# A graph layer on one core: the transposed one-hot built by ScalarE in two operations, Pool's first stage with sixteen early groups

## The edit

`EARLY` goes from 8 to 6, which makes sixteen early groups (64 gathers) of twelve. Their row numbers are loaded by ScalarE's queue, those of the first group on their own. The casts, the diagonal, the addition of `b1` and the clearing of `x_all` leave Pool for ScalarE and VectorE. In the loop each group loads its 512 `dst` numbers to 64 partitions (a broadcast of 2 KB each, 128 KB); ScalarE computes relu(1 - (dst - base - w)^2) in two operations, in place of TensorE's transpose of the one-hot and ScalarE's copy. VectorE's one-hot and its clearing read their constants from a PSUM bank. `dst_win` and `apart` lie in the space of `centred` and `h_cols`. The core of the diff:

```diff
-EARLY = 8
+EARLY = 6
...
-    EARLY_AT = AHEAD + 3
+    EARLY_AT = AHEAD + 1
+    EARLY_REST = EARLY_ROWS % EARLY
...
-        zeros = sb("zeros", [P, P])
+        part = sb("part", [P, 1])
...
+        dst_win = space[0:WIN, 0:UNROLL * GROUP].bitcast(I32).rearrange("w (u e) -> w u e", u=UNROLL)
+        apart = space[0:WIN, UNROLL * GROUP:(UNROLL + 1) * GROUP]
...
+        ps_count, ps_zero = ps_hot[0][:, 0:WIN], ps_hot[0][:, WIN:WIN + 1]
...
@@ sync @@
-            sp.dma_start(early_picks[:, :, :],
-                         src[0:EARLY_GROUPS * EARLY * UNROLL * GROUP].rearrange(
-                             "(s g p k) -> p s g k", s=EARLY_GROUPS, g=EARLY * UNROLL, p=P)[:, :, EARLY * UNROLL - 1, :]
-                         ).then_inc(s_early_picks, 16)
...
+                        sp.wait_ge(s_apart, g - UNROLL + 1)
                     sp.dma_start(edges[:, u, :], group_rows(start_of(i, u))).then_inc(s_edges[u], 16)
+                    start = start_of(i, u)
+                    sp.dma_start(dst_win[:, u, :],
+                                 dst[bass.ds(start, GROUP)].rearrange("(o e) -> o e", o=1).to_broadcast([WIN, GROUP])
+                                 ).then_inc(s_dst_win[u], 16)
...
@@ gpsimd @@
-            pool.memset(x_all[:, BLOCKS - 1:ALL_BLOCKS, :], 0.0).then_inc(s_pad, 1)
...
+            pool.wait_ge(s_first_picks, 16)
+            pool.sem_inc(s_gate_pool, 1)
+            gather_early(0)
             pool.wait_ge(s_early_picks, 16)
-            pool.sem_inc(s_gate_pool, 1)
-            for s in range(EARLY_GROUPS - 3):
+            for s in range(1, EARLY_GROUPS):
                 gather_early(s)
-            pool.wait_ge(s_ids[0], ID_LOADS * 16)
-            for q in range(2):
-                pool.tensor_copy(ids_f[0:ROWS, 0, q, :], ids_i[0:ROWS, 0, q, :]).then_inc(s_cast[0], 1)
-            for s in range(EARLY_GROUPS - 3, EARLY_GROUPS):
-                gather_early(s)
-            pool.wait_ge(s_range, 1)
-            pool.tensor_tensor(diagonal[0:ROWS, :, 0:ROWS],
-                               ident[0:ROWS, 0:ROWS].unsqueeze(1).to_broadcast([ROWS, QUADS, ROWS]),
-                               lowest[0:ROWS, :].unsqueeze(2).to_broadcast([ROWS, QUADS, ROWS]), ALU.mult
-                               ).then_inc(s_diag, 1)
-            pool.wait_ge(s_b_first_kept, 1)
-            pool.wait_ge(s_weights, 80)
-            pool.tensor_tensor(b_first[:, :, :], b_first[:, :, :],
-                               b1_all[:, :].unsqueeze(1).to_broadcast([P, AHEAD, H]), ALU.add
-                               ).then_inc(s_b_first_kept, 1)
...
@@ tensor @@
-                    pe.wait_ge(s_hot, g + 1)
-                    if past(g, 2):
-                        pe.wait_ge(s_hot_cols, g - 1)
-                    for k in range(SUB):
-                        mm = pe.transpose(ps_hot[u % 2][:, k * P:(k + 1) * P], onehot[:, u, k, :], ident[:, :])
-                    mm.then_inc(s_hot_turned, 1)
...
+                    pe.wait_ge(s_hot, g + 1)
...
@@ scalar @@
+            early_src = src[0:EARLY_GROUPS * EARLY * UNROLL * GROUP].rearrange(
+                "(s g p k) -> p s g k", s=EARLY_GROUPS, g=EARLY * UNROLL, p=P)[:, :, EARLY * UNROLL - 1, :]
+            act.dma_start(early_picks[:, 0, :], early_src[:, 0, :]).then_inc(s_first_picks, 16)
+            act.dma_start(early_picks[:, 1:, :], early_src[:, 1:, :]).then_inc(s_early_picks, 16)
...
+                cast_ids(0, (c - CHUNKS + 2) * 2, (c - CHUNKS + 3) * 2)
...
-            act.wait_ge(s_b_first, 1)
-            for k in range(AHEAD):
-                ins = act.activation(b_first[:, k, :], ps_first[k // 4][:, (k % 4) * H:(k % 4 + 1) * H],
-                                     ACT.Copy, scale=scale_all[:, k:k + 1])
-            ins.then_inc(s_b_first_kept, 1)
...
+                    act.wait_ge(s_dst_win[u], (i + 1) * 16)
+                    if past(g, 1):
+                        act.wait_ge(s_hot_cols, g)
+                    act.activation(apart.rearrange("w (k p) -> w k p", k=SUB),
+                                   dst_win[:, u, :].rearrange("w (p k) -> w k p", k=SUB), ACT.Square,
+                                   bias=base_all[0:WIN, bass.ds(g, 1)]).then_inc(s_apart, 1)
                     act.wait_ge(s_edge_turned, g + 1)
                     if past(g, 2):
                         act.wait_ge(s_pre, g - 1)
                     act.activation(edge_cols[:, u % 2, :], ps_edge[u % 2][:, :], ACT.Copy).then_inc(s_edge_cols, 1)
-                    act.wait_ge(s_hot_turned, g + 1)
-                    act.activation(onehot_cols[:, u % 2, :], ps_hot[u % 2][:, :], ACT.Copy).then_inc(s_hot_cols, 1)
+                    act.wait_ge(s_apart, g + 1)
+                    act.activation(onehot_cols[0:WIN, u % 2, :], apart, ACT.Relu, bias=ones[0:WIN, 0:1], scale=-1.0
+                                   ).then_inc(s_hot_cols, 1)
...
@@ vector @@
+            dve.memset(x_all[:, BLOCKS - 1:ALL_BLOCKS, :], 0.0).then_inc(s_pad, 1)
...
+            dve.tensor_tensor(diagonal[0:ROWS, :, 0:ROWS],
+                              ident[0:ROWS, 0:ROWS].unsqueeze(1).to_broadcast([ROWS, QUADS, ROWS]),
+                              lowest[0:ROWS, :].unsqueeze(2).to_broadcast([ROWS, QUADS, ROWS]), ALU.mult
+                              ).then_inc(s_diag, 1)
...
+            for k in range(AHEAD):
+                ins = dve.scalar_tensor_tensor(out=b_first[:, k, :],
+                                               in0=ps_first[k // 4][:, (k % 4) * H:(k % 4 + 1) * H],
+                                               scalar=scale_all[:, k:k + 1], in1=b1_all[:, :],
+                                               op0=ALU.mult, op1=ALU.add)
+            ins.then_inc(s_b_first_kept, 1)
...
-            dve.wait_ge(s_early_raw, EARLY_ROWS * 16)
...
-                        count[:, 0:WIN].unsqueeze(1).to_broadcast([P, SUB, WIN]),
+                        ps_count.unsqueeze(1).to_broadcast([P, SUB, WIN]),
...
-                    dve.tensor_copy(aggr[:, bass.ds((j + AHEAD) * P, P)], zeros[:, :])
+                    dve.tensor_copy(aggr[:, bass.ds((j + AHEAD) * P, P)], ps_zero.to_broadcast([P, P]))
...
+                dve.tensor_copy(ps_count, count[:, 0:WIN])
+                dve.memset(ps_zero, 0.0).then_inc(s_count_kept, 1)
...
+                dve.tensor_scalar(base_all[:, :], base_all[:, :], part[:, 0:1], -1.0, ALU.add, ALU.mult
+                                  ).then_inc(s_rel, 1)
+                dve.wait_ge(s_count_kept, 1)
                 one_hot(0, 0)
                 one_hot(0, 1)
+                dve.wait_ge(s_early_raw, EARLY_ROWS * 16)
```

More of the change, by code:

```diff
@@ L74, in build @@
     assert E % SUB == 0 and FULL_GROUPS == GROUPS - 1 and ID_ROWS == GROUPS + 1 and ROWS <= P
-    assert EARLY_GROUPS * EARLY == ROUNDS - 2 and 3 + SUB < EARLY and EARLY_ROWS % EARLY == 0
+    assert EARLY_GROUPS * EARLY == ROUNDS - 2 and SUB + 1 < EARLY and 0 < EARLY_REST < EARLY - 1
     assert EARLY_AT + EARLY_ROWS <= ALL_BLOCKS - 2 * QUADS * SUB
@@ L116, in build @@
         flag = sb("flag", [1, 1], I32)
-        centred = sb("centred", [P, 2, CHUNK, H])
+        space = sb("space", [P, 4 * CHUNK * H])
+        centred = space[:, 0:2 * CHUNK * H].rearrange("p (a b f) -> p a b f", a=2, b=CHUNK)
+        h_cols = space[:, 2 * CHUNK * H:].rearrange("p (a b n) -> p a b n", a=2, b=CHUNK)
+        dst_win = space[0:WIN, 0:UNROLL * GROUP].bitcast(I32).rearrange("w (u e) -> w u e", u=UNROLL)
+        apart = space[0:WIN, UNROLL * GROUP:(UNROLL + 1) * GROUP]
         mean_all = sb("mean_all", [P, BLOCKS])
-        h_cols = sb("h_cols", [P, 2, CHUNK, P])
         a_out = sb("a_out", [P, 2, CHUNK, H])
@@ L195, in build @@
         s_pad = sem("s_pad")
+        s_count = sem("s_count")
         s_const = sem("s_const")
@@ L231, in build @@
         s_edge_turned = sem("s_edge_turned")
-        s_hot_turned = sem("s_hot_turned")
+        s_dst_win = [sem(f"s_dst_win{u}") for u in range(UNROLL)]
+        s_count_kept = sem("s_count_kept")
+        s_apart = sem("s_apart")
         s_edge_cols = sem("s_edge_cols")
@@ L258, in build @@
         s_out_stored = sem("s_out_stored")
+        s_first_picks = sem("s_first_picks")
         s_early_picks = sem("s_early_picks")
@@ L413, in _ @@
                 sp.wait_ge(s_zero, 1)
+                for par in range(2):
+                    sp.wait_ge(s_a_stored[par], (CHUNKS // 2) * 16)
+                sp.wait_ge(s_b_first, 1)
                 for i in range(3):
@@ L473, in _ @@
                       allow_small_or_imprecise_dtypes=True).then_inc(s_const, 1)
+            pool.iota(part[:, :], pattern=[[0, 1]], base=0, channel_multiplier=1,
+                      allow_small_or_imprecise_dtypes=True).then_inc(s_const, 1)
             pool.memset(eps[:, :], EPS).then_inc(s_const, 1)
-            pool.wait_ge(s_const, 4)
+            pool.wait_ge(s_const, 5)
             pool.affine_select(out=ident[:, :], in_=ident[:, :], compare_op=ALU.not_equal, fill=1.0,
```

(58 more changed lines are left out.)

## The computation

```python
h = jnp.maximum(_layernorm(x, axis=-1), 0.0)
cat = jnp.concatenate((h[src], h[dst], edge_attr), axis=-1)
msg = jax.nn.relu(cat @ W1 + b1)
aggr = jax.ops.segment_sum(msg, dst, num_segments=x.shape[0])
out = x + _layernorm(aggr + h, ln_gamma, ln_beta)
```

## The kernel as it stood

| what | value |
|---|---|
| median of 3 executions | 2000.59 us (1998.44 to 2002.05) |
| the profiled execution: span, first to last instruction | 1998.5 us |
| its own time | not told apart from the three; the lowest, 1998.44 us, is closest to its span |
| PE / DVE / ACT / POOL busy | 84% / 42% / 42% / 75% of the span |
| mean granted TensorE clock | 0.922 of full speed |
| DMA | 252.43 MB, 126 GB/s |
| chain that ended last | POOL 37%, issue 25%, DMA 16%, PE 14% |

### Profiler output for the unedited kernel

The page is one execution under the profiler, slowest core; times in us unless marked ns, Lnnn a source line. Parts: engine busy times, 40 slices in busy tenths (PEclk is TensorE's granted clock), DMA queues, the critical chain, the costliest instruction groups (busy, mean ns, idle before and its releaser), DMA issues.

```text
span 1998.5 us, 51574 instructions
## 1 busy us (share of the span) xinstructions
PE 1675.0 (84%) x13397; PEld 1619.2 (81%) x13397; DVE 847.0 (42%) x2958; ACT 832.9 (42%) x1853; POOL 1501.5 (75%) x1579
## 2 busy tenths in 40 slices
PE   5788889888897888888798788888888888888886
PEld 5688888788887887888787788887888778878786
DVE  7534444444344443444444343343333344334434
ACT  5544444444444444444443343343343334334333
POOL 7777777777777777777777777777777777777775
PEclk9798988898899899899899998999899899999988
DMA  9544444444444444454444444444444444444442
GB/s 267 164 126 120 125 123 125 122 135 114 131 123 122 120 132 125 114 138 121 122 135 111 123 129 117 114 128 122 113 130 115 120 118 130 116 123 125 110 129 74
DMA packets 208223, 252.43 MB, mean 126 GB/s; under 512 B 43789, under 2 KB 132341, under 8 KB 208197
## 3 DMA queue, kind: packets, MB, share of 16 engines
q1 hardware_dynamic: 136756, 139.76, 23.9%
q0 software_dynamic: 50048, 102.60, 20.6%
q10 hardware_dynamic: 21392, 9.77, 1.7%
HBM read 229.38 MB, written 22.59 MB: 126 GB/s over the span
## 4 chain that ended last, share of the span: by engine, by line
POOL 37%; issue 25%; DMA 16%; PE 14%; DVEq 4%; DVE 2%; POOLq 1%; ACT 0%; ACTq 0%; SPq 0%
POOL a_rows L523 34%; DMA a_rows<-table_a,picks 15%; PE ps_pre L683 4%; PE ps_pre L684 4%; DVEq L1209 3%; POOL aggr L486 2%; PE ps_edge L664 2%; PE ps_hot L671 2%; PE ps_sum L694 1%; PE ps_fin L694 1%; DVE msg L1205 1%; POOLq L530 0%; PE ps_sum L701 0%; DVEq L1202 0%; DVE e_norm L1237 0%
## 5 line engine op out<-in xcount | busy, mean ns | idle before, releaser
L523 POOL DMA_INDIRECT a_rows<-table_a,picks x1516 | 1445.1, 953 | 464.5 <-issue 417.8
L906 ACT ACTIVATE msg<-msg 128x512 f32<-128x512 f32 x391 | 246.4, 630 | 1037.8 <-DVE msg L1205 1029.6
L1205 DVE TENSOR_TENSOR msg<-ps_pre,a_rows 128x512 f32<-128x512 f32 x391 | 270.5, 692 | 927.5 <-DMA a_rows<-table_a,picks 643.4
L683 PE MATMUL ps_pre<-w_c,edge_cols 128*128 128x128 f32 x3128 | 650.9, 292 | 0.0
L684 PE MATMUL ps_pre<-b_win,onehot_cols 128*128 128x128 f32 x3128 | 645.3, 290 | 0.0
L683 PEld LDWEIGHTS ps_pre<-w_c,edge_cols 128*128 128x128 f32 x3128 | 522.3, 210 | 0.0
L684 PEld LDWEIGHTS ps_pre<-b_win,onehot_cols 128*128 128x128 f32 x3128 | 517.8, 208 | 0.0
L671 PE MATMUL ps_hot<-ident,onehot 128*128 128x128 f32 x1564 | 262.7, 295 | 11.2 <-DVE onehot L1186 11.2
L694 PE MATMUL ps_sum<-onehot,msg 128*128 128x64 f32 x1568 | 207.3, 276 | 72.4 <-ACT msg L906 69.0
L694 PEld LDWEIGHTS ps_sum<-onehot,msg 128*128 128x128 f32 x1568 | 196.6, 197 | 82.6 <-ACT msg L906 78.4
L664 PE MATMUL ps_edge<-ident,edges 128*128 128x128 f32 x1564 | 259.0, 292 | 1.5 <-ACT dst_f L819 1.4
(11 more groups left out here) (123 smaller groups left out, 1062.8 us busy)
## 6 DMA issues: line engine op xcount, KB each, us to landing
edges<-in_edge_attr SPq DMA_DIRECT2D x391, 256.0 KB
a_rows<-table_a,picks POOLq DMA_INDIRECT x1516
b_win<-table_b SPq DMA_DIRECT2D x391, 32.0 KB
out<-out_rows SPq DMA_DIRECT2D x97, 64.0 KB
table_b<-b_rows ACTq DMA_DIRECT2D x96, 64.0 KB
x_all<-in_x SPq DMA_DIRECT2D x13, 448.0 KB, 5.8
table_a<-a_out SPq DMA_DIRECT2D x13, 448.0 KB, 4.0
table_early<-e_rows ACTq DMA_DIRECT2D x48, 64.0 KB
```

The source lines that it names most:

```text
L523: pool.indirect_dma_start(a_rows[:, u, k, :], None, table_a[:, :], bass.IndirectOffsetOnAxis(ap=picks[:, u, k:k + 1], axis=0),).then_inc(s ...
L683: pe.matmul(to, edge_cols[:, u % 2, k * P:(k + 1) * P], w_c[:, :], start=True, stop=False)
L906: act.activation(msg[:, u % 2, :, :], msg[:, u % 2, :, :], ACT.Relu).then_inc(s_msg, 1)
L1205: dve.tensor_tensor(msg[:, u % 2, :, :].rearrange("p k f -> p (k f)"), ps_pre[u % 2][:, :], a_rows[:, u, :, :].rearrange("p k f -> p (k f) ...
```

## Forecast, written ahead of the run

The prediction took Pool, which issues all 1564 gathers, to bound the kernel. The first stage was to give 8 us and less disturbed gathers perhaps 4, for 1988.5 us, range 1979 to 1996.

## Measured

Faster: a run takes 1.0% less time than it did.

The changed kernel takes 1980.93 us (median of 4, 1980.63 to 1981.28) against 2000.35 us before (median of 4): the ratio is 0.9898, 95% interval 0.9884 to 0.9912, 19.4 us less. The prediction was 1988.5 us, range 1979 to 1996.

What follows compares the result with a forecast made beforehand.

Steps and rivals of the forecast that it cites:

- Pool bounds the kernel, and TensorE and ScalarE are off the path.: In the loop, 1516 gathers with gaps fill 1910 of 1998.5 us; other engines matter only above 5.0 us a group.
- The first stage loses 9.4 us of Pool's time and gives 1.5 back to slower early gathers: Before the loop: 6.4 us of casts, operations and waiting leave Pool, start 3 us earlier; slower gathers cost 1.5; net 8.
- Sixteen gathers move from the loop to the first stage.: The total stays 1564; the sixteen run at the first stage's 1.35 us instead of 1.26, plus 1.5 us.
- Constants in PSUM disturb the gathers less: perhaps 4 us of 14.: In the loop, gathers beside VectorE operations lengthen less if constants come from PSUM; perhaps 4 us of about 14.
- The strongest way to slower, TensorE at its lower clock.: In the loop, TensorE takes 5.6 us a group against 5.0; 60 such groups add 36 us; any slowdown had chance 0.05.

## Review

### Why the prediction was right in the direction and 7.6 us above the measured time

The main cause of the result: Pool, which issues every gather, spends less time in them and between them. About 11 us come from one operand of VectorE's one-hot, the row of counts, which moved from SBUF to PSUM, so that the gathers beside the one-hot are no longer held up. With that operand alone changed, the kernel before went from 2001.08 to 1989.7 us; with the operand alone put back, the changed kernel went from 1980.9 to 1991.7 us. The rest, 8 to 10 us, comes with the packed first stage, in which Pool no longer casts, multiplies, adds or waits, and starts earlier: with it, but with the one-hot's transposes and the SBUF operand back, the kernel took 1991.1 us.

- *Pool bounds the kernel, and TensorE and ScalarE are off the path.* Right. With the transposes put back on TensorE and the packed first stage and the PSUM operands kept, the kernel took 1980.2 us, as with ScalarE's one-hot. The part that names the change, the transposed one-hot in two ScalarE operations, is worth nothing in time.
- *The first stage loses 9.4 us of Pool's time and gives 1.5 back to slower early gathers (those of raw rows, before the table is stored); sum 8.* Right in kind, over-sized by 2.3 us in the changed kernel's trace. Casts, tensor operations and waits went as forecast, 6.4 us. The first gather started 2.0 us earlier (4.66 against 6.61), not 3. The early gathers took 2.6 us more than as many of before and 16 of the loop's, not 1.5. That makes 5.7 us. Single traces are no finer than about 2 us here: with the first stage of before, the loop started at 77.92 us in one kernel and at 79.82 in another. The kernel with the new first stage and the clearing from PSUM, but not the rest, gives 6.7 us in its first stage by its trace; its time was 10 us less than before, of which some 2.8 are shorter gathers in the loop.
- *Sixteen gathers move from the loop to the first stage.* Neutral, as the forecast had it: their number stays 1564. With twelve early groups instead of sixteen the changed kernel took 1981.9 us.
- *Constants in PSUM disturb the gathers less: perhaps 4 us of 14.* This is the mis-sized term. The direction was right; the one-hot's operand alone measured 10.7 to 11.4 us on three pairs of kernels. The bound was on the page: 953 ns of mean over 944 of median, times 1516, about 14 us. I gave it 4 because I saw long gathers beside many VectorE operations and did not count which; the rows that I cited show the mean and the median, not what lies beside a long gather. Counted in the trace of before, 86 of the 109 long gathers start from 0.03 to 0.27 us behind the start of a one-hot, and they hold 12.1 us over 0.944 each. Of the 82 gathers that start from 0.05 to 0.27 us behind one, 81 are long; with the operand in PSUM it is 0 of 69.
- *The strongest way to slower, TensorE at its lower clock.* It did not happen as a delay. From 200 to 1900 us the granted clock was 0.91 of full speed (the upper level is 2.4 GHz) against 0.93, and over the whole run a product took 303 ns in the mean instead of 292, but Pool's waits show picks and its own issue gaps alone. The price was also misread: a group has sixteen products, not eight, and in the trace of before they take from 87.89 to 91.34 us, 3.4 us and not 2.5, most of it at the lower clock. A group would have taken 6.5 us so, not 5.6.

The two misses in size pull against each other: the loop gave 12.8 us by the trace where 4 were forecast, the first stage 5.7 where 8 were. So the distance of 7.6 us between forecast and time is smaller than the miss of the larger term.

The trace of before had a second sign of the cause. VectorE's addition of the gathered rows reads one operand from PSUM and runs 0.69 us, longer than the one-hot, yet none of the 159 gathers that start from 0.03 to 0.54 us behind its start is longer than 0.95 us. The `out_rows` operation reads two tensors from SBUF, and all 12 gathers that start well inside it are long.

The Trainium skill, "SBUF — State Buffer", section "Who interferes with whom", says that a VectorE instruction with two SBUF inputs contends with a GpSimd instruction that reads SBUF, and that one with at most one SBUF input, outside the two-port modes, does not. The trace agrees for a gather that starts shortly behind the one-hot: 1.14 us instead of 0.94 at 1012.36 us, and none so beside a one-hot with its counts in PSUM. It does not show a gather held during the whole one-hot: none of the 40 that start from 0.31 to 0.42 us behind its start is long. The 86 long ones fit a gather that meets the one-hot 0.13 us after its own start and then waits for its end; this is an estimate from their starts, their lengths and 0.415 us of one-hot. That it reads its row numbers at that point is my reading, and no run here shows what it reads when.

Where the two start almost together, the one-hot is the longer: in the 14 pairs before in which it starts 0 to 0.02 us ahead, it takes 0.45 to 0.48 us instead of 0.42, and the gather keeps its 0.94 or 0.95, as at 1062 us. The same section of the Trainium skill says that issue order decides who blocks. The recorded starts do not bear that out by themselves, as at 1062 us the one-hot starts 0.03 us ahead and is still the longer; which of the two was served first is not shown.

### What to carry to other kernels

When an engine's queue sets the time, look at the mean of its commonest instruction against the median: the gap times the count is what interference costs, here 9 ns x 1516 = 14 us, and counting which instructions of another engine the long ones start beside points to the cause before any run. Moving one operand of VectorE's two-input one-hot from SBUF to PSUM bought 11 us here, and taking 100 us of transposes off TensorE, which was not the limit, bought nothing. Work that is shifted between stages of the same queue, as the early gathers are, is expected to pay only as far as it fills a gap; here sixteen early groups instead of twelve changed nothing that the runs resolve.

### What the runs showed that was not expected

ScalarE's new operations cost more than the copy they replace, which was 587 ns. The changed kernel's groups:

```profile
L894 ACT ACTIVATE space<-space,base_all 64x512 f32<-64x512 int32 x391 | 474.1, 1213 | 13.3 <-issue 10.1
...
L902 ACT ACTIVATE onehot_cols<-space,ones 64x512 f32<-64x512 f32 x391 | 277.4, 709 | 0.0
```

The square reads int32 in steps of four elements, 16 bytes, and takes 1213 ns for 512 columns on 64 partitions; the relu, which reads them in a row, takes 709. The Trainium skill, "SBUF — State Buffer", section "Door 1: The DMA port swizzle", says that each access that moves to a new line of 16 bytes pays a penalty; the trace agrees in kind, but the type and the function differ between the two as well, and no run here took them apart.

The 128 KB more per group raised the share of the DMA engines in the loop from 0.45 to 0.54 and the rate from 123 to 153 GB/s (200 to 1900 us), and Pool's issue did not change: 945 ns with that load, 944 without it.
